# Attention in a four-layer kernel: the value product moved to the end of the next unit, the output product one unit later

### What does this kernel compute?

```python
def _L1_xattn_ref(inputs_q, inputs_kv, Wq, Wk, Wv, Wo):
    H, HD = (16, 128)
    q = (inputs_q @ Wq).reshape(b, sq, H, HD) * (1.0 / np.sqrt(HD))
    k = (inputs_kv @ Wk).reshape(b, skv, H, HD)
    v = (inputs_kv @ Wv).reshape(b, skv, H, HD)
    scores = jnp.einsum('bqhd,bkhd->bhqk', q, k)
    attn = jax.nn.softmax(scores, axis=-1)
    ctx = jnp.einsum('bhqk,bkhd->bqhd', attn, v).reshape(b, sq, H * HD)
    return ctx @ Wo
...
x = x + _L1_xattn_ref(_layernorm(x, axis=-1), ctx_2048, ...)
```

### Which lines change?

- TensorE's order in unit n becomes: scores of n, query of n+1, the quarter of the values, first half of the output of n-2, key of n+1, second half of the output of n-2, value product of n-1, and in a group's last unit the first quarter of the next group's values.
- The query and the value product have a bank each. The key is made in score bank 0 and the values in score banks 1 and 3, each after that bank's exponential.
- ScalarE takes the copies of the moved probabilities of n-1 one by one behind the exponentials of n, and GpSimd makes their low parts in unit n. The moves stay 16 to a unit; all but the first four now also wait for the low part of the same quarter of n-1, and the reciprocal that releases them waits for the low part of the first quarter of n-1 alone.
- The reciprocals are kept for four units in place of two.
- VectorE's LayerNorm statistics, one block behind one unit before, are dealt out behind three or four units, and the transposes for the second pair of batches over the last two units of the first.

```diff
-        zeros = al.sb("zeros", [KD])
-        sums = al.sb("sums", [4, TB])
-        neg_max, total, inv = sums[:, 0], sums[:, 1], sums[:, 2:4]
+        sums = al.sb("sums", [6, TB])
+        zeros, neg_max, inv = sums[:, 0], sums[:, 1], sums[:, 2:6]
         score_bank = [al.ps(f"score{t}", [S]) for t in range(TB)]
         out_bank = [al.ps(f"out{t}", [D]) for t in range(2)]
-        qk_bank = al.ps("qk", [S])
-        vo_bank = al.ps("vo", [S])
+        q_bank = al.ps("q", [S])
+        o_bank = al.ps("o", [S])
...
                 for q in range(Q4):
+                    if q > 0 and not (known(n) and n == 0):
+                        sp.wait_ge(p_ready, (n - 1) * Q4 + (q + 1))
...
                         refill(r, *after)
 
             def group(r, g):
-                h1, h2 = 2 * g + 1, 2 * g + 2
+                n, h1, h2 = 4 * g, 2 * g + 1, 2 * g + 2
+                boundary = known(g) and g == GROUPS - 1
+                final = known(g) and g == PAIRS * GROUPS - 1
+                if not (known(g) and g == 0):
+                    low(r, n - 1, after=("o", h1 - 2))
                 split(r, "q", h1, q_done, 2 * h1)
                 split(r, "k", h1, k_done, 2 * h1, after=("q", h1))
-                low(r, 4 * g, after=("k", h1))
-                split(r, "o", 2 * g, out_done, 4 * TB * g)
-                low(r, 4 * g + 1, after=("o", 2 * g))
-                last_weights = None
-                if not (known(g) and g == PAIRS * GROUPS - 1):
+                low(r, n, after=("k", h1))
+                split(r, "o", h1 - 1, out_done, 2 * TB * (h1 - 1))
+                low(r, n + 1, after=("o", h1 - 1))
+                if not final:
+                    split(r, "q", h2, q_done, 2 * h2)
+                    split(r, "k", h2, k_done, 2 * h2, after=("q", h2))
+                if boundary:
+                    ctx_lo(1, 0)
+                    ctx_lo(1, 1)
+                low(r, n + 2, after=None if final else ("k", h2))
+                if not final:
                     split(r, "v", g + 1, v_done, 4 * g + 4)
-                    split(r, "q", h2, q_done, 2 * h2, after=("v", g + 1))
-                    split(r, "k", h2, k_done, 2 * h2, after=("q", h2))
-                    last_weights = ("k", h2)
-                low(r, 4 * g + 2, after=last_weights)
-                if known(g) and g == GROUPS - 1:
-                    for c in range(4):
-                        ctx_lo(1, c)
-                split(r, "o", h1, out_done, 2 * TB * h1)
-                low(r, 4 * g + 3, after=("o", h1))
-
-            pool.memset(zeros[:, :], 0.0).then_inc(zeros_ready, 1)
...
             def key(n):
                 act.wait_ge(k_done, n + 1)
-                act.activation(k_hi[:, :], qk_bank[:, :], ACT.Copy).then_inc(k_hi_ready, 1)
...
             def unit(r, g, p):
                 n = 4 * g + p
-                first, last = known(n) and n == 0, known(n) and n == LAST
+                last = known(n) and n == LAST
+                if not (known(n) and n < 2):
+                    head_output(n - 2)
+                if p == 0:
+                    values(4 * g, 0, 0, score_bank[3])
                 for t in range(TB):
                     act.wait_ge(max_ready, n * TB + (t + 1))
-                    if not (first and t < 2):
+                    if not (known(n) and n == 0 and t < 2):
                         act.wait_ge(p_turned, n * TB + (t - 1))
                     act.activation(probs[:, t % 2, :], score_bank[t][:, :], ACT.Exp, bias=neg_max[:, t:t + 1],
-                                   accum_out=total[:, t:t + 1]).then_inc(exp_ready, 1)
-                boundary = known(n) and n == UNITS - 1
-                if boundary:
-                    for c in range(4):
-                        ctx_hi(1, c)
-                    ln.scalar_hi(act, 2, xT_hi, 0)
-                if not last:
-                    query(n + 1)
-                if not first:
-                    head_output(n - 1)
-                if boundary:
-                    ln.scalar_hi(act, 3, xT_hi, 1)
+                                   accum_out=inv[:, p, t:t + 1]).then_inc(exp_ready, 1)
+                    if t == 3 and not last:
+                        query(n + 1)
+                    if not (known(n) and n == 0):
+                        turned(n - 1, t)
+                if p < 3:
+                    values(4 * g + 1 + p, (0, 1, 1)[p], (1, 0, 1)[p], score_bank[1])
                 if not last:
                     key(n + 1)
-                turned(n, 0)
-                turned(n, 1)
-                if p == 0:
-                    values(4 * g + 1, 0, 1, None)
-                elif p == 1:
-                    values(4 * g + 3, 1, 1, None)
-                elif p == 3 and not last:
-                    values(4 * g + 4, 0, 0, 4 * g + 3)
-                turned(n, 2)
-                turned(n, 3)
-                if p == 0:
-                    values(4 * g + 2, 1, 0, None if first else 4 * g)
+                if known(n) and n in (UNITS - 2, UNITS - 1):
+                    i = n - (UNITS - 2)
+                    for c in (2 * i, 2 * i + 1):
+                        ctx_hi(1, c)
+                    ln.scalar_hi(act, 2 + i, xT_hi, i)
...
             def unit(r, g, p):
                 n = 4 * g + p
-                first, last = known(n) and n == 0, known(n) and n == LAST
-                boundary = known(n) and n == UNITS - 1
+                last = known(n) and n == LAST
+                outputs = not (known(n) and n < 2)
+                before = r - 1 if p < 2 and known(g) and g == GROUPS else r
                 for t in range(TB):
                     dve.wait_ge(scored, n * TB + (t + 1))
                     dve.tensor_reduce(neg_max[:, t:t + 1], score_bank[t][:, :], AX.X, ALU.max,
                                       negate=True).then_inc(max_ready, 1)
-                for t in range(TB):
-                    turn(n, t)
-                dve.wait_ge(p_turned, (n + 1) * TB)
-                if not first:
-                    dve.wait_ge(p_ready, n * Q4)
-                dve.reciprocal(inv[:, p % 2, :], total[:, :]).then_inc(p_movable, 1)
-                if boundary:
-                    ln.vector_lo(dve, 2, xT_hi, xT_lo, 0)
-                    ln.vector_norm(dve, 3, 3)
+                    if p == 0 and t == 0:
+                        values(4 * g, 0, 0, score_bank[3])
+                turn(n, 0)
+                turn(n, 1)
+                if outputs:
+                    head_output(n - 2)
+                turn(n, 2)
+                turn(n, 3)
                 if not last:
                     project_q(n + 1)
-                if not first:
-                    head_output(n - 1)
-                if boundary:
-                    ln.vector_lo(dve, 3, xT_hi, xT_lo, 1)
+                dve.wait_ge(p_turned, (n + 1) * TB)
+                if not (known(n) and n == 0):
+                    dve.wait_ge(p_ready, (n - 1) * Q4 + 1)
+                dve.reciprocal(inv[:, p, :], inv[:, p, :]).then_inc(p_movable, 1)
+                if p < 3:
+                    values(4 * g + 1 + p, (0, 1, 1)[p], (1, 0, 1)[p], score_bank[1])
+                for t in range(2):
+                    if outputs:
+                        add(before, n - 2, (p - 2) % 4, t)
                 if not last:
                     project_k(n + 1)
-                before = r - 1 if p == 0 and known(g) and g == GROUPS else r
-                for t in range(2):
-                    if not first:
-                        add(before, n - 1, 1 - p % 2, t)
-                if p == 0:
-                    values(4 * g + 1, 0, 1)
-                elif p == 1:
-                    values(4 * g + 3, 1, 1)
-                elif p == 3 and not last:
-                    values(4 * g + 4, 0, 0)
                 for t in range(2, TB):
-                    if not first:
-                        add(before, n - 1, 1 - p % 2, t)
-                if p == 0:
-                    values(4 * g + 2, 1, 0)
+                    if outputs:
+                        add(before, n - 2, (p - 2) % 4, t)
+                if known(n) and n in (UNITS - 2, UNITS - 1):
+                    i = n - (UNITS - 2)
+                    ln.vector_lo(dve, 2 + i, xT_hi, xT_lo, i)
+                    if i == 0:
+                        ln.vector_norm(dve, 3, 3)
...
             def group(r, g):
                 for p in range(4):
                     unit(r, g, p)
-                    if known(g) and p == 1 and g == 0:
-                        stats.compute(dve, 2, 2)
-                        ln.vector_norm(dve, 2, 2)
-                    if known(g) and p == 1 and g == GROUPS:
-                        stats.compute(dve, 0, 2)
+                    if known(g) and g == 0:
+                        if p < 2:
+                            stats.read(dve, 2 + p)
+                        elif p == 2:
+                            stats.finish(dve, 2, 2)
+                        else:
```

(165 more changed lines are left out.)

### Where does the old version spend its time?

How to read it: one execution, slowest core, us unless ns; L and a number is a source line. 1 busy time by engine, 2 the same in 40 slices (tenths; PEclk the granted TensorE clock), 3 DMA queues, 4 the chain that set the end, 5 groups by cost and what they waited for, 6 DMA issues and landing times. The chain is left out here.

```text
span 2350.9 us, 29076 instructions
## 1 busy us (share of the span) xinstructions
PE 1977.7 (84%) x9625; PEld 1618.6 (69%) x9625; DVE 1350.1 (57%) x2075; ACT 830.9 (35%) x1603; POOL 1047.1 (45%) x857
## 2 busy tenths in 40 slices
PE   0259858880879999999887999999996999999999
PEld 0127647660757787777776788787775788888887
DVE  7883558776565655656557566556565533333333
ACT  3212158770434444444433344444442211111111
POOL 2655532216555655656645665565645101222200
PEclk9779979995889999999988999999998999999999
DMA  4053399985223333333322332333322000000001
GB/s 163 0 211 99 122 321 383 381 300 166 81 71 95 85 87 92 85 96 92 103 73 76 91 96 77 92 100 83 85 70 90 25 12 28 27 27 27 0 1 72
DMA packets 138772, 245.90 MB, mean 105 GB/s; under 512 B 23872, under 2 KB 49216, under 8 KB 138688
## 3 DMA queue, kind: packets, MB, share of 16 engines
q1 hardware_dynamic: 121280, 186.11, 25.4%
q0 software_dynamic: 17408, 58.73, 8.7%
HBM read 136.22 MB, written 41.42 MB: 76 GB/s over the span
## 5 line engine op out<-in xcount | busy, mean ns | idle before, releaser
L1255 POOL TENSOR_TENSOR t_pT_lo<-t_pT_raw,t_pT_hi 128x512 fp32r<-128x512 f32 x256 | 329.1, 1291 | 380.7 <-ACT t_pT_hi L1321 374.5
L1321 ACT ACTIVATE t_pT_hi<-t_pT_raw 128x512 fp32r<-128x512 f32 x256 | 161.0, 630 | 296.5 <-DMA t_pT_raw<-t_blocks 296.4
L1408 DVE STREAM_TRANSPOSE t_blocks<-t_probs 128x512 f32<-128x512 f32 x256 | 172.0, 701 | 70.1 <-ACT t_probs L1330 68.9
L1714 DVE TENSOR_TENSOR f_lin<-f_lin,f_silu 128x512 f32<-128x512 f32 x64 | 44.6, 699 | 287.0 <-PE f_lin L51 287.0
L1330 ACT ACTIVATE t_probs<-t_score,t_sums 128x512 f32<-128x512 f32 x256 | 173.0, 681 | 87.1 <-DVE t_sums L1417 49.3
L1400 DVE SCALAR_TENSOR_TENSOR x_res<-t_out,t_sums,x_res 128x512 f32<-128x512 f32 x256 | 180.0, 743 | 10.3 <-PE t_out L51 10.3
L1641 POOL TENSOR_TENSOR f_w_hi<-w_raw,f_zeros 128x1024 fp32r<-128x1024 f32 x16 | 30.5, 1904 | 317.6 <-PE f_gate L51 314.3
L1417 DVE TENSOR_REDUCE t_sums<-t_score 128x1 f32<-128x512 f32 x256 | 162.4, 683 | 0.0
L51 PE MATMUL t_vo<-t_wv_hi,t_cT_hi 128*128 128x256 f32 x512 | 146.3, 286 | 1.8 <-DVE t_v_lo L1387 1.4
L1674 ACT ACTIVATE f_silu<-f_gate 128x512 f32<-128x512 f32 x64 | 38.3, 598 | 307.1 <-PE f_gate L51 307.1
L51 PE MATMUL t_vo<-t_wv_hi,t_cT_lo 128*128 128x256 f32 x512 | 144.8, 283 | 0.0
(11 more groups left out here) (260 smaller groups left out, 5971.8 us busy)
## 6 DMA issues: line engine op xcount, KB each, us to landing
t_pT_raw<-t_blocks SPq DMA_DIRECT2D x1024, 64.0 KB, 2.0
e_up_raw<-in_L_ffn_Wrt_up_dram SPq DMA_DIRECT2D x47, 512.0 KB, 6.7
e_down_raw<-in_L_ffn_Wrt_down_dram SPq DMA_DIRECT2D x47, 512.0 KB, 6.3
tokens_by_expert<-e_xg SPq DMA_DIRECT2D x1, 12032.0 KB, 39.3
e_xg<-tokens_by_expert SPq DMA_DIRECT2D x47, 256.0 KB, 6.5
outputs_by_expert<-e_y_out SPq DMA_DIRECT2D x47, 256.0 KB, 6.7
wq_raw<-in_L_xattn_Wq_dram POOLq DMA_DIRECT2D x32, 256.0 KB, 3.7
wk_raw<-in_L_xattn_Wk_dram POOLq DMA_DIRECT2D x32, 256.0 KB, 3.4
```

The costliest lines, as they stand in the source:

```text
L1255: pool.tensor_tensor(pT_lo[:, q], pT_raw[:, q], f32(pT_hi[:, q]), ALU.subtract).then_inc(p_ready, 1)
L1321: act.activation(pT_hi[:, q], pT_raw[:, q], ACT.Copy).then_inc(p_hi_ready, 1)
L1408: dve.transpose(blocks[:, :, :, t, :].rearrange("p a t j -> p t a j"), probs[:, t % 2, :].rearrange("p (t a j) -> p t a j", a=Q4, j=BLK)). ...
L1714: dve.tensor_tensor(lin_bank[k][:, :], lin_bank[k][:, :], silu[:, k, :], ALU.mult).then_inc(mid_done, 1)
```

### How long did it take before?

| | before |
|---|---|
| median of 3 runs | 2359.31 us |
| profiled execution: its own time, its span | 2352.57 us, 2350.9 us |
| granted TensorE clock, mean | 0.95 |
| busy: TensorE, VectorE, GpSimd, ScalarE | 84%, 57%, 45%, 35% of the span |
| attention: first scores, last scores begin | 605.2 us, 1759.5 us |

### Faster or slower?

Run time went down by 4.2%.

The changed kernel takes 2258.55 us (median of 4 runs, 2254.71 to 2264.39) beside 2358.84 us for the kernel before: a ratio of 0.9577, with a 95% interval from 0.9556 to 0.9599. Its profiled execution took 2254.71 us, with a span of 2253.1 us and a mean granted clock of 0.961.

What follows compares the result with a forecast made beforehand. It took TensorE to bound attention's steady stretches and its waits as the gain: 17 + 12 + 18 + 3 = 50 us, taken as 44 for tighter queues, giving 2315 us, range 2290 to 2350.

Steps and rivals of the forecast that it cites:

- TensorE as the limit, and its waits as the gain: Attention's steady stretches: TensorE busy 96.80 of 100 us, so its waits, 96.4 us in all, are what can be won.
- The steady units: Steady attention units: reordered products and a bank for queries save 42 us of TensorE's waits, less 24 new; net 18.
- allowance for new waits: New small TensorE waits on first scores, o_lo and values' weights: 1.5 us in each of 16 groups, 24 us.
- The statistics blocks: Two q_lo waits behind VectorE's LayerNorm statistics, 14.0 and 11.7 us: dealing the blocks out saves 17 of 25.7 us.
- The change of batch pair: Transposes at the pair change, 12.6 us waiting on xT_lo, 19 us lost at clock 0.83: two units save 12 us.
- The tail: End of attention: stays bound by the last moves, but one more output fills its wait, saving 3 us.
- The way to slower: Copies between ScalarE's exponentials: late moves hold up scores, 1.8 us in 64 units, 115 us; 2424 us; slower 0.10.
- the 6 us taken off for tighter queues: Whole sum: 50 us of gains taken as 44 for added work on queues in tighter order.

### Why was the prediction right in direction and too small?

**What caused the gain.** The main cause is a loop through several engines that the kernel before could not cover in every unit: exponential, turn, reciprocal, 16 moves, copies, next exponential. It took 16.3 us, 10.0 of them for SyncE to issue the moves, and no two units of a plain group had their first exponentials less than 16.25 us apart. (A plain group is one without a statistics block and without the change of batch pair.) TensorE's work was about 19.4, 16.5, 13.6 and 16.5 us in the four units of a group, since the quarters of the values lay 2, 1, 0, 1: the second unit's value product, in the middle of the third, needs them all. Sent to the end of the unit, the value product lets each unit make one quarter, so every unit has more work than the loop, and the copies can stand between the exponentials, where the moves have landed. Plain groups fell from some 70 us to 66.6, 42.6 us in all.

That this loop was most of the loss is shown in the kernel before itself. With only half of the moves issued, order and banks untouched, it took 2307.17 us, 52 less; its plain groups took 67.3 us, which is 34.9 of the 42.6 us. The other 7.7 us fit the wait on the residual add, 0.8 us about once a group, which stays in that run and is gone in the changed kernel, where the output product comes a unit later; no run took that by itself. In the changed kernel, dealing the values out unevenly again cost 53 us, 39.1 of them in plain groups, and putting the copies ahead of the exponentials 46, but only 17.1 there. Both together cost 124, 89.5 of them in plain groups, far more than the two apart. The even shares thus weigh more than the place of the copies; but uneven shares cost little where the loop is short, as the run with half of the moves shows.

**TensorE as the limit, and its waits as the gain: right.** In the steady stretch of the changed kernel TensorE was busy for 419.39 of 420 us.

**The steady units: the failed step.** The prediction took TensorE's waits on the low parts of the probabilities (pT_lo) and of the query (q_lo) and on the residual add as three things, each with its own cure, and set 24 us of new waits against 42 us saved: net 18. This allowance for new waits is the step that failed. Plain groups gained 42.6 us, because no new waits came: TensorE is idle for 0.61 of 420 us there. The first exponential comes 1.7 us into the unit in place of 6.0 in a group's fourth, which fits, though no run took it apart. Two of the three, the small waits on pT_lo and q_lo, were one thing: both went with half of the moves. Nor was the bank that query and key shared a large cause: with the key alone back in the query's bank the changed kernel took 2267.24 us, 9 more. Of the 35.8 us on q_lo in the kernel before, 25.7 stood behind the statistics blocks, where VectorE was late with q_lo, and the loop made the rest.

**The statistics blocks: right mechanism, mis-sized, and only in part by the dealing out.** This is the second term that was too small. Counted at 17 us, two thirds of the 25.7 us of waits behind the blocks; the two groups gained 18.2 and 15.9, 34.1 together, of which some 7 are their share of the loop's loss at the rate of the plain groups. With the blocks whole in the changed kernel the time was 2269.78 us, and the two groups cost 8.3 us more, for blocks that held VectorE 19.2 us. In the kernel before with half its moves, where the loop is out of the way, they cost 26.6 us over its plain groups (81.4 and 79.8 beside 67.3), for blocks of 23.4 us. So the new order absorbs more than half of a block, and dealing it out takes away the rest.

**A wait costs more than its idle time.** The same 9,625 matmuls were busy for 1977.7 us before and 1955.7 after. Around the 14.0 us wait, the 40 us from 640 to 680 held 104 matmuls before; at the rate of the steady stretch after (2119 in 420 us) they would hold 202, so 19.4 us were lost. TensorE was idle for 15.0 of the 40 us, and the granted clock fits the rest: it had fallen to its lower level (1.2 of 2.4 GHz) for a part of the window and averaged 0.83. After the change it averaged 0.96 in the same window, which then held 171 matmuls. The Trainium skill's page "TensorE: Matmul & The Clock Gate", in its Part 1, says that the half clock is the default and that activity releases it; the rows agree in direction. The prediction counted this for the change of pair alone, and the statistics blocks by their waits.

**The change of batch pair: right, mis-sized.** Counted at 12 us, measured at 17.8 (90.6 to 72.8 us in that group). With half of the moves left out of the kernel before, this group still took 89.0 us, so the loop was little of it; no run took the change of pair by itself. **The tail: right**, 3 us counted, 2.0 measured.

**The way to slower: not met, but close.** It was that the copies between the exponentials would meet late moves. In the changed kernel ScalarE waited for no move in the steady stretch. VectorE did, 1.4 us between 690 and 1090 us, so the moves land just in time. With the values dealt unevenly the loop showed itself as 15.8 us from reciprocal to reciprocal; it stands against units of 16.5.

**The sum.** Of the 46 us by which the terms fell short of the 96.5 us measured in the groups, 24.6 are the steady units, 17.1 the statistics blocks and 5.8 the change of pair, with 1.0 the other way in the tail; the 6 us taken off for tighter queues were not needed.

### What carries over to other kernels?

Where several engines wait for each other in turn, look for the loop that closes over one iteration, transfers and queue order included, add it up, and compare it with the shortest iteration of the limiting engine, not with the mean. Uneven shares of work make such a loop visible, and evening them out can be worth more than shortening any wait; one wait by name can be only where the loop is seen. The Trainium skill's page "DMA: Bandwidth & Descriptors", under Rules for kernel authors, says to issue a transfer early and to wait on its semaphore late; the runs agree on the waiting side, with transfers of the same number and size. Between 690 and 1090 us ScalarE waited 106.7 us for moves in the kernel before, 7.7 us with even units and the copies just ahead of the next unit's exponentials, and not at all with the copies between them.

### What did the runs show of the hardware?

SyncE's 16 moves of 64 KB took 10.0 us in its queue, and 8 of them took 4.9, so some 0.62 us each went by there. The loop's 11.5 us of moving, from the reciprocal to the last landing, were mostly these 10.0 us; a move landed 2.0 us after its issue (median).

A VectorE operation can be held up by GpSimd. In the statistics block of the kernel before, the same form of operation on 128x8 took 1.56 us at one use and 0.17 us at the next. The long one ended at 654.28 us, just behind GpSimd's operation, which ended at 654.24:

```profile
652.72 1.56 DVE L119 TENSOR_TENSOR rstd_work<-rstd_work,mean_var 128x8 f32<-128x8 f32 x1
...
654.72 0.17 DVE L119 TENSOR_TENSOR rstd_work<-rstd_work,mean_var 128x8 f32<-128x8 f32 x1
```

```profile
652.97 1.27 POOL L1237 TENSOR_TENSOR t_wq_lo<-wq_raw,t_wq_hi 128x512 fp32r<-128x512 f32 x1
```

It is not the first use that is long. In the changed kernel with the copies ahead of the exponentials, the fourth use of another of these operations took 6.11 us and ended at 668.18, as four operations of GpSimd in a row ended at 668.14:

```profile
662.07 6.11 DVE L118 SCALAR_TENSOR_TENSOR rstd_work<-rstd_root 128x8 f32<-128x8 f32 x1
```

```profile
662.53 3.76 POOL L1256 TENSOR_TENSOR t_pT_lo<-t_pT_raw,t_pT_hi 128x512 fp32r<-128x512 f32 x3
666.26 1.88 POOL L1234 TENSOR_TENSOR t_wv_hi<-wv_raw,t_sums 128x1024 fp32r<-128x1024 f32 x1
```

In the eight traces of this case, between 590 and 1330 us, 23 of the 128x8 operations took 0.89 us or more, and each ended 0.01 to 0.04 us behind an operation of GpSimd. No run changed GpSimd's work alone.
